# Two chained attention blocks: ScalarE copies moved quarters to an idle PSUM bank, GpSimd scales all tiles, the last moved tile travels in two parts

### What is the reference?

```python
# x: (32, 128, 32, 32) f32; N = 32*32 = 1024 tokens, C = 128 channels
def block(x, gamma, beta, Wq, bq, Wk, bk, Wv, bv, Wo, bo, groups):
    h = group_norm(x, gamma, beta, groups)          # over C/groups channels and all pixels
    q, k, v = h @ Wq.T + bq, h @ Wk.T + bk, h @ Wv.T + bv
    attn = softmax(q @ k.T * C ** -0.5)             # 1024 x 1024 per image
    return x + ((attn @ v) @ Wo.T + bo)
x = block(x, ..., groups=32)
x = block(x, ..., groups=8)
```

### Which lines change?

1. For image-blocks 2 to 6, ScalarE makes two passes over a moved quarter: the high part as before, and a plain copy into `ps_trans`, which TensorE does not use in these slots. VectorE subtracts from the copy in PSUM. Only image-block 7 still reads `moved`.
2. From step 2 on, GpSimd scales all eight tiles; ScalarE scaled tiles 4 and 5 before.
3. The last of the four moved tiles is halved, written and fetched in two parts of 512 keys. Quarters 0 and 1 wait for the first part only.
4. TensorE's transposes of quarter 4 wait until the bank is empty of quarter 3. After the last scores, products come ahead of transposes, and the three transpose banks rotate in another order.

```diff
-STEADY_ACT_DIVIDES = {5: 4, 6: 5}
+STEADY_ACT_DIVIDES = {}
...
+        def parts_of(tile):
+            return (slice(0, HALF), slice(HALF, N)) if tile == MOVED - 1 else (slice(0, N),)
...
-            return [ps_trans, *ps_scores][(quarter - TILES // 2) % 3] if b == STEPS - 1 else ps_trans
+            return [*ps_scores, ps_trans][(quarter - TILES // 2) % 3] if b == STEPS - 1 else ps_trans
...
+                for i, keys in enumerate(parts_of(tile)):
+                    sp.wait_ge(halves_ready, halved(b, tile, i))
+                    sp.dma_start(planes[n][:, :, keys], halves[n % 2][:, :, keys]) \
+                        .then_inc(last_part_written if i else halves_written[n % 2], 16)
...
+                sp.dma_start_transpose(moved[:, keys.start // P:keys.stop // P, tile * P:(tile + 1) * P].bitcast(U16),
+                                       planes[n].rearrange("p h k -> (p h) k")[:, keys]) \
+                    .then_inc(last_part_ready if i else moved_ready, 16)
...
                 fetch_transposed(b, MOVED - 1)
+                fetch_transposed(b, MOVED - 1, 1)
...
+                for keys in parts_of(tile):
+                    pool.tensor_copy(halves[n % 2][:, :, keys], probs[b % 2][:, tile, keys].bitcast(U16)
+                                     .rearrange("p (k h) -> p h k", h=2)).then_inc(halves_ready, 1)
...
-                    divide(8 * a + 6, parity, 6)
+                    for tile in range(MOVED, TILES - 1):
+                        divide(8 * a + tile, parity, tile)
...
+                if quarter == 2:
+                    act.wait_ge(last_part_ready, 16 * (b - MOVED_FROM + 1))
+                source = moved[:, 2 * quarter:2 * quarter + 2, :].rearrange("p t q -> p (t q)")
+                act.activation(probs_t[quarter % 2][HIGH][:, :], source, ACT.Copy).then_inc(trans_high, 2)
+                if b < STEPS - 1:
+                    act.wait_ge(trans_emptied, 2 * turn(b, quarter))
+                    act.activation(ps_trans[:, :], source, ACT.Copy).then_inc(moved_copied, 1)
...
-                    last = turn(b, 4) if b == STEPS - 1 and quarter == 7 else \
-                        turn(b - 1, 7) if is_moved(b, quarter - 1) else turn(b, quarter) - 1
+                    last = turn(b, quarter) - (3 if b == STEPS - 1 and quarter in (6, 7) else 1)
                     pe.wait_ge(trans_emptied, 2 * last + i + 1)
...
-                    if ahead and ahead[1] < TILES and (now or ahead[1] >= 4) and not is_moved(*ahead):
+                    if now and ahead and not is_moved(*ahead):
                         transposes(*ahead)
                     if product_in(a, slot):
                         products(*product_in(a, slot))
+                    if not now and 4 <= ahead[1] < TILES:
+                        transposes(*ahead)
...
+                source = ps_trans[:, :]
+                if b < STEPS - 1:
+                    dve.wait_ge(moved_copied, moved_tile(b, quarter) + 1)
+                else:
+                    source = moved[:, 2 * quarter:2 * quarter + 2, :].rearrange("p t q -> p (t q)")
+                    dve.wait_ge(trans_high, 2 * turn(b, quarter) + 2)
+                dve.tensor_tensor(low_part[:, :], source, high_part[:, :].bitcast(F32), ALU.subtract) \
+                    .then_inc(trans_emptied, 2)
```

More of the change, by code:

```diff
@@ L246, in two_blocks @@
         halves_written = [sem(f"halves_written{i}") for i in (0, 1)]
+        last_part_written = sem("last_part_written")
         moved_ready = sem("moved_ready")
+        last_part_ready = sem("last_part_ready")
+        moved_copied = sem("moved_copied")
         pv_done = sem("pv_done")
@@ L382, in moved_tile, with halved @@
             return MOVED * (b - MOVED_FROM) + tile
+        def parts_of(tile):
+            return (slice(0, HALF), slice(HALF, N)) if tile == MOVED - 1 else (slice(0, N),)
+        def halved(b, tile, i):
+            return (MOVED + 1) * (b - MOVED_FROM) + tile + i + 1
         def first(m):
@@ L470, in write_halves, with fetch_transposed @@
                 n = moved_tile(b, tile)
[L471 to L478, removed]
+                for i, keys in enumerate(parts_of(tile)):
+                    sp.wait_ge(halves_ready, halved(b, tile, i))
+                    sp.dma_start(planes[n][:, :, keys], halves[n % 2][:, :, keys]) \
+                        .then_inc(last_part_written if i else halves_written[n % 2], 16)
+            def fetch_transposed(b, tile, i=0):
+                n, keys = moved_tile(b, tile), parts_of(tile)[i]
+                if i:
+                    sp.wait_ge(last_part_written, 16 * (b - MOVED_FROM + 1))
+                else:
+                    sp.wait_ge(halves_written[n % 2], 16 * (n // 2 + 1))
                 if tile == 0 and b > MOVED_FROM:
                     sp.wait_ge(trans_emptied, 2 * turn(b - 1, 3) + 2)
-                sp.dma_start_transpose(moved[:, :, tile * P:(tile + 1) * P].bitcast(U16),
-                                       planes[n].rearrange("p h k -> (p h) k")).then_inc(moved_ready, 16)
+                sp.dma_start_transpose(moved[:, keys.start // P:keys.stop // P, tile * P:(tile + 1) * P].bitcast(U16),
+                                       planes[n].rearrange("p h k -> (p h) k")[:, keys]) \
+                    .then_inc(last_part_ready if i else moved_ready, 16)
             for b in range(MOVED_FROM, STEPS):
@@ L572, in halve @@
                 wait(pool, halves_written[n % 2], 16 * (n // 2))
-                pool.tensor_copy(halves[n % 2][:, :, :], probs[b % 2][:, tile, :].bitcast(U16)
-                                 .rearrange("p (k h) -> p h k", h=2)).then_inc(halves_ready, 1)
+                if tile == 1:
+                    wait(pool, last_part_written, 16 * (b - MOVED_FROM))
+                for keys in parts_of(tile):
+                    pool.tensor_copy(halves[n % 2][:, :, keys], probs[b % 2][:, tile, keys].bitcast(U16)
+                                     .rearrange("p (k h) -> p h k", h=2)).then_inc(halves_ready, 1)
             def normalised(f, source, half):
@@ L717, in high_moved @@
                 act.wait_ge(moved_ready, 16 * moved_tile(b, MOVED))
-                act.activation(probs_t[quarter % 2][HIGH][:, :],
-                               moved[:, 2 * quarter:2 * quarter + 2, :].rearrange("p t q -> p (t q)"), ACT.Copy) \
-                    .then_inc(trans_high, 2)
+                if quarter == 2:
[5 more added lines that the diff above has]
+                    act.activation(ps_trans[:, :], source, ACT.Copy).then_inc(moved_copied, 1)
             def high_probs(b, quarter):
@@ L938, in transposes_half @@
                         pe.wait_ge(exp_done, 6)
-                if b == STEPS - 1 and quarter in (5, 6):
+                if b == STEPS - 1 and quarter in (4, 5):
                     if i == 0:
@@ L1228, in low_moved @@
                 high_part, low_part = probs_t[quarter % 2]
-                dve.wait_ge(trans_high, 2 * turn(b, quarter) + 2)
-                dve.tensor_tensor(low_part[:, :], moved[:, 2 * quarter:2 * quarter + 2, :].rearrange("p t q -> p (t q)"),
-                                  high_part[:, :].bitcast(F32), ALU.subtract).then_inc(trans_emptied, 2)
+                source = ps_trans[:, :]
+                if b < STEPS - 1:
+                    dve.wait_ge(moved_copied, moved_tile(b, quarter) + 1)
+                else:
+                    source = moved[:, 2 * quarter:2 * quarter + 2, :].rearrange("p t q -> p (t q)")
+                    dve.wait_ge(trans_high, 2 * turn(b, quarter) + 2)
+                dve.tensor_tensor(low_part[:, :], source, high_part[:, :].bitcast(F32), ALU.subtract) \
+                    .then_inc(trans_emptied, 2)
             def low_probs(b, quarter):
```

### What did one profiled run look like?

How to read it: one execution, slowest core, us unless ns; L and a number is a source line. 1 busy time by engine, 2 the same in 40 slices (tenths; PEclk the granted TensorE clock), 3 DMA queues, 4 the chain that set the end, 5 groups by cost and what they waited for, 6 DMA issues and landing times.

```text
span 288.0 us, 4044 instructions; the slowest of 8 cores (281.4 to 288.0 us)
## 1 busy us (share of the span) xinstructions
PE 259.8 (90%) x1337; PEld 213.5 (74%) x1337; DVE 232.3 (81%) x463; ACT 189.2 (66%) x310; POOL 151.3 (53%) x155
## 2 busy tenths in 40 slices
PE   7999999999999399996799997998989969996795
PEld 7978888888888286785577866786667848884683
DVE  2799978789878389886998989988998767975564
ACT  1459877788686365884749685696648747584442
POOL 3549605236882077941879249761879415731100
PEclk9999999999999989999999999999999998999799
DMA  5600000000599603793049801797039941599010
GB/s 162 203 3 0 0 2 1 0 1 2 179 153 187 68 0 147 172 210 57 19 147 262 158 0 75 208 228 150 1 146 235 148 130 73 136 232 205 11 39 36
DMA packets 55556, 30.15 MB, mean 105 GB/s; under 512 B 50672, under 2 KB 51184, under 8 KB 55536
## 3 DMA queue, kind: packets, MB, share of 16 engines
q1 hardware_dynamic: 55536, 29.90, 45.5%
HBM read 2.63 MB, written 14.68 MB: 60 GB/s over the span
## 4 chain that ended last, share of the span: by engine, by line
PE 26%; DMA 23%; DVE 19%; POOL 9%; issue 9%; ACT 7%; SPq 6%; POOLq 0%; DVEq 0%; ACTq 0%
DMA planes<-halves 11%; DMA moved<-planes 11%; DVE probs_t_low L1230 7%; SPq L482 5%; POOL halves L573 5%; DVE ps_scores L1207 5%; PE ps_out L839 4%; ACT probs_t_high L718 3%; POOL probs L563 3%; PE ps_trans L950 3%; PE ps_out L841 3%; PE ps_out L840 3%; PE ps_scores L923 3%; PE ps_scores L924 2%; PE ps_scores L926 2%
## 5 line engine op out<-in xcount | busy, mean ns | idle before, releaser
L735 ACT ACTIVATE probs<-ps_scores,neg_max 128x1024 f32<-128x1024 f32 x62 | 69.2, 1116 | 34.9 <-DVE neg_max L1207 34.7
L1207 DVE CUSTOM_DVE_ANT_0 ps_scores<-ps_scores,row_term 128x1024 f32<-128x1024 f32 x62 | 76.0, 1226 | 9.4 <-PE ps_scores L926 8.6
L563 POOL TENSOR_SCALAR probs<-probs,inv_sum 128x1024 f32<-128x1024 f32 x46 | 51.5, 1123 | 56.2 <-DVE inv_sum L1215 55.6
L839 PE MATMUL ps_out<-probs_t_high,v_high 128*128 128x512 f32 x128 | 56.2, 439 | 22.8 <-DVE probs_t_low L1230 22.0
L1230 DVE TENSOR_TENSOR probs_t_low<-moved,probs_t_high 128x1024 fp32r<-128x1024 f32 x24 | 43.4, 1808 | 16.7 <-ACT probs_t_high L718 16.7
L1223 DVE TENSOR_TENSOR probs_t_low<-ps_trans,probs_t_high 128x512 fp32r<-128x512 f32 x76 | 48.8, 683 | 4.4 <-ACT probs_t_high L711 4.2
L841 PE MATMUL ps_out<-probs_t_high,v_low 128*128 128x512 f32 x128 | 51.5, 403 | 0.0
L840 PE MATMUL ps_out<-probs_t_low,v_high 128*128 128x512 f32 x128 | 51.3, 401 | 0.0
L711 ACT ACTIVATE probs_t_high<-ps_trans 128x512 fp32r<-128x512 f32 x76 | 41.1, 592 | 15.2 <-PE ps_trans L950 13.6
L923 PE MATMUL ps_scores<-hn_s_high,g_high 128*128 128x512 f32 x122 | 50.4, 413 | 0.0
L839 PEld LDWEIGHTS ps_out<-probs_t_high,v_high 128*128 128x128 f32 x128 | 24.5, 192 | 34.0 <-issue 18.2
(11 more groups left out here) (145 smaller groups left out, 326.5 us busy)
## 6 DMA issues: line engine op xcount, KB each, us to landing
planes<-halves SPq DMA_DIRECT2D x24, 512.0 KB, 3.3
image<-in_x SPq DMA_DIRECT2D x3, 512.0 KB, 7.9
out<-image SPq DMA_DIRECT2D x3, 512.0 KB, 2.7
image<-in_x SPq DMA_DIRECT2D x2, 256.0 KB, 2.9
w_raw<-in_weights SPq DMA_DIRECT2D x4, 128.0 KB, 5.5
out<-image SPq DMA_DIRECT2D x2, 256.0 KB, 2.0
moved<-planes SPq DMA_TRANSPOSE x24, 5.5
column<-in_vectors SPq DMA_DIRECT2D x1, 6.0 KB, 4.4
```

Source lines behind the costliest of these rows:

```text
L563: pool.tensor_scalar(probs[parity][:, tile, :], probs[parity][:, tile, :], inv_sum[parity][:, tile:tile + 1], 1.0, ALU.mult, ALU.mult) \
L735: act.activation(probs[parity][:, tile, :], scores_banks(a, tile)[:, :], ACT.Exp, scale=-1.0, bias=neg_max[parity][:, tile:tile + 1], accu ...
L839: pe.matmul(ps, stationary[HIGH], moving[HIGH], start=start, stop=False)
L1207: dve.tensor_tensor_reduce(out=banks[:, :], in0=banks[:, :], in1=row_term[parity][:, tile:tile + 1].broadcast_to([P, N]), scale=-1.0, scal ...
```

### How fast was the old version?

| what | us |
|---|---|
| time, median of 3 (lowest to highest) | 290.49 (290.39 to 293.18) |
| profiled execution: time / span of its slowest core | 289.87 / 288.0 |
| TensorE busy | 259.8 (90%) |
| VectorE busy | 232.3 (81%) |
| ScalarE busy | 189.2 (66%) |
| GpSimd busy | 151.3 (53%) |
| exponential of one tile on ScalarE, mean | 1.116 |
| one scaling of a tile on GpSimd, mean | 1.123 |
| longest wait of TensorE's products for VectorE's low parts | 4.9 |
| on the chain that ended last: DMA writing halves / fetching moved | 11% / 11% |

### What did the forecast say?

TensorE, busy 90% of the span, waits 22.0 us for VectorE's low parts in the moved quarters' slots. Gains of 8, 3.5 and 1.7 us, about 13 us, less 5 us cost give 8 us: 282.5 us, range 277 to 288 us.

### Faster or slower?

Faster: a run takes 3.6% less time than it did.

The changed kernel takes 0.964 of the time before (95% interval 0.956 to 0.972), which is 280.5 us of the 291; run again beside the experiments it took 0.976 (0.970 to 0.982). So it is faster by 7 to 10 us. The span of the profiled execution fell from 288.0 us (core 3) to 278.4 us (core 0).

The account below looks back on a forecast made before the run.

Parts of the forecast that it names:

- Shorter low parts: Slots of moved quarters: slow low parts lose about 1.5 us, ScalarE limits slots to about 3.8 us; 8 us over five steps.
- The last tile's first part lands 1.7 us earlier: Last moved tile's landing: the smaller last fetch lands some 1.7 us before the present 4.95 us.
- The copy takes 1.0 us back at quarter 0: Quarter 0: ScalarE's extra pass takes back about 1.0 us of the earlier landing, leaving 0.7 us in five steps, 3.5 us.
- The scalings on GpSimd are worth nothing: Scalings moved to GpSimd free ScalarE only in slots where TensorE sets the pace, and are worth nothing themselves.
- Quarter 4's transposes and ScalarE as the new limit: Transposes no longer fill the wait for quarter 3's low part; ScalarE limits three slots: about 1 us a step, 5 us.
- The last step gains 1.7 us: Last step, which has no copy: it keeps the full 1.7 us of the earlier landing.
- The way to a slower kernel: ScalarE's copy ahead of the exponential delays maxima and scores, 1 us lost in each of 16 slots: near 301 us.

Follow-up runs that it names:

- second set of runs: Scalings of tiles 4 and 5 back on ScalarE, and two parts only, timed with their own runs of the kernel before: mean spans 275.1, 278.5 and 282.8 us.

### Why was the prediction right in its sum, and where its terms were off?

The forecast was 282.5 us, 8 us faster, for a range of 277 to 288 us; the ratio of 0.964 gives 280.5 us, and run again the changed kernel had 0.976. A slot, below, is one tile's scores with one quarter's product, from one row maxima of VectorE to the next; eight make a step. **The gain has two causes, worth about 4 us and, net, 2 to 6 us. The last moved tile, sent in two parts, lands 0.6 to 1.1 us earlier: alone, this took 4.3 us off the mean span of the cores (282.8 to 278.5 us). And two slots of each step lose VectorE's wait for GpSimd: the low part of a moved quarter, read from a PSUM copy, takes 1.22 us and not up to 2.85 us, and slots 1 and 2 take 41.9 us over six steps and not 53.2 us. Of those 11.3 us, the copy gives back 5.6 to 7 us in slot 7, where it delays data that have just landed.** The two depend on each other in the time: with the tile sent in one piece and the copy kept, the mean span was 285.3 us against 285.0 us before, and 218.0 us against 218.6 us from step 2 on in the profiles. With the two parts kept and the copy in SBUF, the kernel took 1.002 of the time before, and without any copy 0.977.

- *Shorter low parts, 0.8 us in each of two slots, 8 us in all.* The mechanism was right: copied to PSUM, 41.9 us in slots 1 and 2; copied to SBUF, 53.0 us. The size was too small: 11.3 us. I had held the slots at 3.8 us, the work of ScalarE with its second pass. They went to 3.54 us and 3.32 us, as the front parts that ScalarE makes in these slots are shorter than the one of slot 0 (0.48 us and 0.37 us against 0.68 us). The Trainium skill, SBUF — State Buffer, section "Who interferes with whom", has the rule behind it: a VectorE instruction with two SBUF inputs contends with a GpSimd instruction that reads SBUF, and the later of the two blocks fully. The traces agree: before, every low part over 2 us (76 on the eight cores) ended 1.07 to 1.09 us after the GpSimd pass in which it had begun, and none of the 79 that were read from PSUM inside such a pass took over 1.23 us.
- *The last tile's first part lands 1.7 us earlier.* This step missed. From the maxima of slot 4 to ScalarE's first pass over moved data, cores 4 to 7 took 13.6 us before and 12.9 us with the two parts alone, and 14.1 us against 13.0 to 13.3 us where the copy was there: 0.6 to 1.1 us earlier. The smaller transfers save about 0.9 us: from the issue of the write to ScalarE's first pass it takes 9.6 us and not 10.5 us. GpSimd also has the first part separated 0.9 us sooner, but this comes to nothing, since SyncE is then still issuing the fetch of the tile ahead (2.83 us in one such step, with the write issued 0.05 us after it): with the two parts alone the write was issued 3.3 us after the maxima of slot 4, and before the change 3.1 us. With the two parts alone the kernel took 282.0 us, 0.984 of the time before.
- *The copy takes 1.0 us back at quarter 0.* This was right to within the scatter of slot 7. The copy adds 5.6 us there over five steps with the tile in one piece (28.4 to 34.0 us), and 5.6 to 7 us in two parts (23.2 us without it, 28.8 and 30.2 us with it), 1.1 to 1.4 us a step. Together with the overestimate above, slot 7 gained nothing (28.4 us before, 28.8 and 30.2 us after), where 3.5 us was forecast.
- *The scalings on GpSimd are worth nothing.* Right: with them back on ScalarE the kernel took 281.6 us, 0.978, and each slot stayed.
- *Quarter 4's transposes and ScalarE as the new limit cost 1 us a step, 5 us.* Half of it is there. Transposes that must wait until quarter 3 has left the bank no longer fill TensorE's wait for quarter 3's low part: slots 3 and 4 grew from 39.8 us to 42.1 us, 0.46 us in each of five steps. They did so without the copy too (42.2 us), and not with the two parts alone (39.8 us). ScalarE as a limit cost nothing in slot 0, the one with its longest front part: it took 3.80 us in most steps both before and after.
- *The last step gains 1.7 us.* It gained less. From its last maxima to the end it gained 1.1 us on cores 4 to 7 (26.3 to 25.2 us), and 1.2 us with the two parts alone; with the tile in one piece it stayed at 26.4 us.

In sum: -11.3 us in slots 1 and 2, +2.3 us in slots 3 and 4, +0.4 us in slot 7, -1.1 us in the end, together 9.7 us of span on cores 4 to 7 (283.4 to 273.7 us), with 0.0 us net left for the other slots and the opening. The forecast of 8 us came near it partly by luck: a gain taken for too small (by 3.3 us) and a cost taken for too large (by 2.7 us) made up for a landing taken for too early (3.9 us in slot 7 and 0.6 us at the end). The way to a slower kernel that the prediction named, ScalarE with its copy delaying the maxima in four slots of five steps (20 slots, of which its 301 us prices 16), happened in slot 7 alone.

What is settled only roughly: how much the copy brings once the two parts are there. From step 2 on it is 4 to 6 us in single profiles (215.3 us without, 211.1 and 209.0 us with it). In the mean span of the cores it is 1.9 us (280.9 and 279.0 us), from three and four executions that lie 2.3 and 3.6 us apart; in the second set of runs the whole change but for the scalings lies 3.4 us below the two parts alone (275.1 and 278.5 us), although it also has the longer slot 4. By the time of the slowest core alone it cannot be told from nothing (285.5 us and 0.977 without it, 284.5 us and 0.976 with it). Whether the quarter 4 transposes, put behind quarter 3's product rather than ahead of it, would win the 2.3 us back was not tried, nor whether the first part would be sent sooner if SyncE issued its write ahead of the fetch of the tile before it.

### What carries over to other kernels?

Where a two-input VectorE operation runs beside GpSimd and takes more than twice its usual time, look at whether it starts just inside a GpSimd instruction; moving one operand to PSUM removes the wait, even when another engine has to spend a pass on it. Put that pass where nothing waits for it: the same copy that frees 11 us in two slots costs 5.6 to 7 us in the slot where data have just landed, so add up slot by slot before adding up engine by engine. When a tile is sent in parts to get it earlier, look first at whether the queue that sends it is free when the first part is ready; here it was busy for another 1.5 us. And a new tenant of an idle bank also moves the waits of the old one: here the transposes lost the gap that they used to fill.

### What did the runs show of the hardware?

The wait goes both ways. In the kernel before, a small GpSimd operation that began within a low part read from SBUF took 1.11 us; beside a low part read from PSUM it takes 0.22 us. GpSimd's timeline, first before (VectorE's low part ran from 170.09 us for 1.21 us), then after (from 196.97 us for 1.22 us):

```profile
170.26 1.11 POOL L551 TENSOR_SCALAR gather_back<-group_spread_sum 128x32 f32<-128x32 f32 x1 [0.69 <-DVE group_spread_sum L1109]
```

```profile
197.15 0.22 POOL L572 TENSOR_SCALAR gather_back<-group_spread_sum 128x32 f32<-128x32 f32 x1 [0.69 <-DVE group_spread_sum L1140]
```

A late landing costs twice. On core 0 of the changed kernel one slot 7 lasted 8.9 us, and the stretches around it, each with its length, TensorE's busy time, that of its weight loads, VectorE, ScalarE and GpSimd, the granted clock, the DMA share and GB/s, are these:

```profile
150.00:159.10 9.10, 7.99 (x43) 6.43 (x40) 5.80 (x10) 2.88 (x6) 3.27 (x3) 1.00 1.17 191
159.10:163.00 3.90, 0.46 (x1) 0.49 (x2) 1.77 (x6) 3.90 (x6) 0.00 (x0) 0.69 0.05 9
163.00:168.50 5.50, 5.50 (x16) 4.26 (x16) 3.94 (x10) 4.38 (x7) 4.23 (x8) 0.60 0.00 0
168.50:172.00 3.50, 3.50 (x19) 2.94 (x19) 3.20 (x7) 2.96 (x5) 2.17 (x3) 1.00 0.39 152
```

TensorE was busy for 0.46 of 3.9 us; the granted clock, 1.00 before, was 0.69 on average there and 0.60 for the next 5.5 us, so mostly at the lower of its levels, 1.2 and 2.4 GHz, although TensorE was then busy throughout. The slot 0 that followed took 4.94 us and not 3.80 us. The Trainium skill, TensorE: Matmul & The Clock Gate, section "What's actually happening", says that the throttled state is the default and that activity releases it. The rows agree as far as they go: after the 5.5 us in which TensorE was busy the clock is back at 1.00. Slot 7 and slot 0, summed over the steps, move together: 23.2 us and 23.1 us without the copy, 34.0 us and 24.9 us with the copy and the tile in one piece.
